# State space stage: 512-column projection pieces, state sums once for two units, and one of 16 dbu products on GpSimd

### Which function is being tuned?

```python
xs = _cross_scan(x)                       # row order, column order, and both reversed
x_dbl = jnp.einsum('bkdl,kcd->bkcl', xs, x_proj_weight)
dts, Bs, Cs = (x_dbl[:, :, :R], x_dbl[:, :, R:R + N], x_dbl[:, :, R + N:])
dts = jnp.einsum('bkrl,kdr->bkdl', dts, dt_projs_weight)
A = -jnp.exp(A_logs).reshape(K, D, N)
dt = jax.nn.softplus(dts + dt_projs_bias[None, :, :, None])

def step(h, inp):                         # along L, from h = 0
    dtt, ut, bt, ct = inp
    dA = jnp.exp(dtt[..., None] * A)
    h = h * dA + (dtt * ut)[..., None] * bt[:, :, None, :]
    y = jnp.einsum('bkdn,bkn->bkd', h, ct)
    return (h, y)

ys = ys + Ds.reshape(K, D)[None, :, :, None] * u
y = _cross_merge(ys, H, W)                # then LayerNorm, GELU, and the later stages
```

### What does the change do?

Four things are changed in the state space stage. Projection pieces are 512 columns wide (with half as many pieces, and other slots). The sums of a pair of units are issued in one step for all columns, where before they were issued in two. For unit 12 of each 16 the product dbu is made by GpSimd, four units ahead, from a tile dtu_wide. A DMA fills that tile by reading 8 rows of dtu, which another DMA has stored to DRAM, 16 times over. There are four dbu buffers for three, the first scan inputs of a direction wait for the B half of bc alone, and the counts that engines wait for are adapted. Cut to its core:

```diff
@@ -28,6 +28,10 @@
 AT_REST, AT_LOGSUM, AT_SUM, AT_U = 0, 1, 3, 5
+POOL_AT = (12,)
+LEAD = 4
+POOL_UNITS = len(POOL_AT) * HALVES
+DVE_UNITS = BU - POOL_UNITS
 GROUP = 32
@@ -49,7 +53,22 @@
     return blk, pair, ki, 2 * ki + pair, s, cg
-def ssm_phase(nc, io, xy):
+def on_pool(u):
+    return u % HU in POOL_AT
+def pool_before(u):
+    return u // HU * len(POOL_AT) + sum(at < u % HU for at in POOL_AT)
+def dve_before(u):
+    return u - pool_before(u)
+def ssm_phase(nc, io, xy, dtu_copy):
     with ExitStack() as ctx:
@@ -91,7 +110,8 @@
         grp = [sb(f"grp{p}", [128, PARTS, HALF]) for p in range(2)]
-        dbu = [sb(f"dbu{i}", [128, L]) for i in range(3)]
+        dbu = [sb(f"dbu{i}", [128, L]) for i in range(LEAD)]
+        dtu_wide = sb("dtu_wide", [128, L])
         hst = [sb(f"hst{i}", [128, L]) for i in range(NH_ST)]
...
@@ -119,17 +140,17 @@
         def bc_jobs(nb, k, *slots):
-            return [(slot, ("bc", nb, k, *divmod(n, 2))) for n, slot in enumerate(slots, 4 - len(slots))]
+            return [((slot, slot + 1), ("bc", nb, k, *divmod(n, 2))) for n, slot in enumerate(slots)]
         def z_jobs(h, first):
-            return [(first, ("z", h, 0)), (first + 4, ("z", h, 1))]
+            return [((first,), ("z", h, 0)), ((first + 4,), ("z", h, 1))]
         SLOT_JOBS = sorted(
-            [job for h in range(2, HALVES + 2) for job in z_jobs(h, (h - 1) * 2 * HU - 7)]
-            + bc_jobs(0, 1, 1, 5, 9, 13) + bc_jobs(0, 3, 17, 21, 31, 35)
-            + [(133, ("dts", 1, 0)), (137, ("dts", 1, 1))]
-            + bc_jobs(1, 0, 145, 149, 159, 163) + bc_jobs(1, 2, 167, 171, 175, 179))
+            [job for h in range(HALVES) for job in z_jobs(h + 2, 2 * HU * h + 25)]
+            + bc_jobs(0, 1, 1, 5, 9, 13) + bc_jobs(0, 3, 17, 21, 33, 37)
+            + [((133, 134), ("dts", 1, 0)), ((137, 138), ("dts", 1, 1))]
+            + bc_jobs(1, 0, 145, 149, 161, 165) + bc_jobs(1, 2, 169, 173, 177, 181))
         FIRST_JOBS = [("dts", 0, 0), ("dts", 0, 1), ("z", 0, 0), ("z", 0, 1)] + [
@@ -137,15 +158,15 @@
         def pieces(job):
-            return [(0, q) for q in range(2)] if job[0] == "z" else [(i, q) for q in range(2) for i in range(2)]
+            return 1 if job[0] == "z" else 2
         def ahead(job):
-            return job[0] != "z" and job[1] == 1 or job[0] == "z" and job[1] >= HALVES
-        def sum_steps(p):
-            return (2 * p + 5, 2 * p + 6) if p % (UNITS // 2) == 0 else (2 * p + 4, 2 * p + 5)
+            return job[1] >= HALVES if job[0] == "z" else job[1] == 1
+        def sum_step(p):
+            return 2 * p + 5 if p % (UNITS // 2) == 0 else 2 * p + 4
         def prep_at(img, u, at, has_next):
@@ -200,35 +221,61 @@
                     sp.dma_start(udup[i * BLK:(i + 1) * BLK, :], src).then_inc(u_loaded, DMA)
-            def stack(prep, pair):
-                for t, ready, loaded, q0 in ((spR, dt_done, dt_loaded, 0), (spE, dtu_done, dtu_loaded, 2)):
-                    sp.wait_ge(ready, prep + 1)
-                    for part in range(PARTS):
-                        for half in range(2):
-                            q = q0 + half
-                            sp.dma_start(grp[pair][q * GROUP:(q + 1) * GROUP, part, :],
-                                         t[part * GROUP:(part + 1) * GROUP, half * HALF:(half + 1) * HALF]).then_inc(loaded, DMA)
+            def group_dma(t, prep, pair, half, part, q, loaded):
+                sp.dma_start(grp[pair][q * GROUP:(q + 1) * GROUP, part, :],
+                             t[part * GROUP:(part + 1) * GROUP, half * HALF:(half + 1) * HALF]).then_inc(loaded, DMA)
+            def group_dt(prep, pair):
+                sp.wait_ge(dt_done, prep + 1)
+                for part in range(PARTS):
+                    for half in range(2):
+                        group_dma(spR, prep, pair, half, part, half, dt_loaded)
+            def group_dtu(prep, pair):
+                sp.wait_ge(dtu_done, prep + 1)
+                sp.dma_start(dtu_copy[pair], spE[:]).then_inc(dtu_stored, DMA)
+                for part in range(PARTS):
+                    for half in range(2):
+                        group_dma(spE, prep, pair, half, part, 2 + half, dtu_loaded)
+                    if part == 1:
+                        sp.wait_ge(dtu_stored, (prep + 1) * DMA)
+            def widen(b, u):
+                _, pair, ki, _, s, cg = unit(u)
+                if not (isinstance(b, int) and b * BU + u == POOL_AT[0]):
+                    sp.wait_ge(pool_dbu_done, b * POOL_UNITS + pool_before(u))
+                r0 = ki * BLK + cg * GROUP + s * D8
+                sp.dma_start(dtu_wide[:],
+                             dtu_copy[pair, r0:r0 + D8, :].unsqueeze(0).to_broadcast([NS, D8, L])).then_inc(wide_loaded, DMA)
             sp.wait_ge(s_xn, 2)
             load_u(0, 0, 0)
-            stack(0, 0)
+            group_dt(0, 0)
+            group_dtu(0, 0)
+            widen(0, POOL_AT[0])
             def body(b, has_next):
                 for h in range(HALVES):
-                    if h == HALVES - 1 and not has_next:
-                        break
                     blk, pair = divmod(h, 2)
-                    if pair == 1:
+                    more = h < HALVES - 1 or has_next
+                    prep = b * HALVES + h + 1
+                    if pair == 1 and more:
                         sp.wait_ge(dtu_done, b * HALVES + h + 1)
...
                         load_u(nb, nblk, b * NBLK + blk + 1)
-                    stack(b * HALVES + h + 1, 1 - pair)
+                    if more:
+                        group_dt(prep, 1 - pair)
+                    if more:
+                        group_dtu(prep, 1 - pair)
+                        if h < HALVES - 1:
+                            widen(b, (h + 1) * HU + POOL_AT[0])
+                        else:
+                            widen(b + 1, POOL_AT[0])
@@ -261,12 +308,12 @@
             pe.wait_ge(s_xn, 2)
-            def x_cols(i, b, k, part):
+            def x_cols(i, b, k, half):
                 v = xy[i][:, bass.ds(b * L, L)]
                 if k % 2 == 0:
-                    return v[:, part * (HALF // 2):(part + 1) * (HALF // 2)]
-                return rows(v)[:, part * (WW // 4):(part + 1) * (WW // 4), :]
+                    return v[:, half * HALF:(half + 1) * HALF]
+                return rows(v)[:, half * (WW // 2):(half + 1) * (WW // 2), :]
             def z_copied(b, job):
@@ -279,25 +326,21 @@
             def z_piece(b, job, n, bank=pz):
-                i, q = pieces(job)[n]
-                out = bank[:, q * (HALF // 2):(q + 1) * (HALF // 2)]
                 kind, half = job[0], job[-1]
+                cols = slice(half * HALF, (half + 1) * HALF)
                 if kind == "dts":
-                    mm = nc.tensor.matmul(out, wr[i][:].rearrange("p a r -> p (a r)"), x_cols(i, b + job[1], 0, 2 * half + q),
-                                          start=(i == 0), stop=(i == 1))
+                    mm = nc.tensor.matmul(bank[:, :], wr[n][:].rearrange("p a r -> p (a r)"), x_cols(n, b + job[1], 0, half),
+                                          start=(n == 0), stop=(n == 1))
                 elif kind == "z":
...
                     blk, pair = divmod(h, 2)
-                    if n == 0:
-                        pe.wait_ge(dts_ready, img * 2 + 2)
-                    part = 2 * half + q
-                    mm = nc.tensor.matmul(out, wz[:, pair, blk, :, :],
-                                          dts[pair][:, part * (HALF // 2):(part + 1) * (HALF // 2)], start=True, stop=True)
+                    pe.wait_ge(dts_ready, img * 2 + 2)
+                    mm = nc.tensor.matmul(bank[:, :], wz[:, pair, blk, :, :], dts[pair][:, cols], start=True, stop=True)
                 else:
                     _, nb, k, j, _ = job
-                    mm = nc.tensor.matmul(out, wbc[i][:, k, j, :, :], x_cols(i, b + nb, k, 2 * half + q),
-                                          start=(i == 0), stop=(i == 1))
-                if n == len(pieces(job)) - 1:
+                    mm = nc.tensor.matmul(bank[:, :], wbc[n][:, k, j, :, :], x_cols(n, b + nb, k, half),
+                                          start=(n == 0), stop=(n == 1))
+                if n == pieces(job) - 1:
                     mm.then_inc(z_full, 1)
@@ -324,10 +367,10 @@
                 last.then_inc(dtu_bcast, 1)
-            def sums(b, p, q):
+            def sums(b, p):
                 blk, pair, _, _, s, _ = unit(2 * p)
-                if p % (UNITS // 2) == 0 and q == 0:
+                if p % (UNITS // 2) == 0:
                     pe.wait_ge(u_loaded, (b * NBLK + blk + 1) * 2 * DMA)
@@ -336,20 +379,17 @@
                                              udup[:, half * HALF:(half + 1) * HALF], start=True, stop=False)
-                if q == 0:
-                    pe.wait_ge(hc_done, ONE + b * BU + 2 * p + 2)
+                pe.wait_ge(hc_done, ONE + b * BU + 2 * p + 2)
                 for half in range(2):
...
```

(88 more changed lines are left out.)

### Where does the old version spend its time?

How to read it: one execution, slowest core, us unless ns; L and a number is a source line. 1 busy time by engine, 2 the same in 40 slices (tenths; PEclk the granted TensorE clock), 3 DMA queues, 4 the chain that set the end, 5 groups by cost and what they waited for, 6 DMA issues and landing times. The chain is left out here.

```text
span 2617.1 us, 30246 instructions
## 1 busy us (share of the span) xinstructions
PE 2247.3 (86%) x11010; PEld 884.1 (34%) x11010; DVE 1706.4 (65%) x1328; ACT 1013.6 (39%) x1155; POOL 1171.6 (45%) x499
## 2 busy tenths in 40 slices
PE   7986789867898678986757889999988899999998
PEld 3321222211222113221111245445431455555554
DVE  4699999999999999999997644554543311111111
ACT  2344454454444544444434344444432311212111
POOL 0588887888888888888883010000001200000000
PEclk9999999999999999998899699999985999999999
DMA  3101011010110101101002142322403011010100
GB/s 87 25 17 25 20 38 26 17 25 17 37 31 17 25 17 33 33 17 25 17 17 66 44 95 57 81 65 57 107 14 101 11 52 48 25 48 24 46 26 12
DMA packets 46397, 101.08 MB, mean 39 GB/s; under 512 B 14312, under 2 KB 15272, under 8 KB 45864
## 3 DMA queue, kind: packets, MB, share of 16 engines
q1 hardware_dynamic: 46248, 99.16, 14.9%
HBM read 32.99 MB, written 9.50 MB: 16 GB/s over the span
## 5 line engine op out<-in xcount | busy, mean ns | idle before, releaser
L664 POOL TENSOR_TENSOR hc<-hst,bc 128x1024 f32<-128x1024 f32 x384 | 902.8, 2360 | 244.0 <-DVE hst L612 214.8
L612 DVE TENSOR_TENSOR_SCAN hst<-pda,dbu 128x1024 f32<-128x1024 f32 x384 | 875.0, 2279 | 12.3 <-DVE dbu L603 10.3
L312 PE MATMUL pda<-grp,sel 32*128 32x512 f32 x1536 | 457.7, 672 | 276.9 <-DVE dbu L603 276.0
L476 ACT ACTIVATE pda<-pda,a_neg 128x1024 f32<-128x1024 f32 x384 | 417.5, 1087 | 587.8 <-PE pda L312 587.4
L603 DVE TENSOR_TENSOR dbu<-pdtu,bc 128x1024 f32<-128x1024 f32 x384 | 461.6, 1202 | 56.3 <-PE pdtu L323 55.0
L323 PE MATMUL pdtu<-grp,sel 32*128 32x512 f32 x1536 | 458.0, 674 | 0.0
L349 PE MATMUL py<-hc,ssum 128*32 128x256 f32 x3072 | 344.4, 521 | 3.3 <-POOL hc L664 3.0
L1627 DVE SCALAR_TENSOR_TENSOR termA<-pA,b,gA 128x1024 f32<-128x1024 f32 x16 | 20.6, 1285 | 462.7 <-PE pB L1492 450.6
L312 PEld LDWEIGHTS pda<-grp,sel 32*128 32x128 f32 x1536 | 120.8, 191 | 539.3 <-DVE dbu L603 480.0
L1534 ACT ACTIVATE hid<-ph,b 128x1024 f32<-128x1024 f32 x96 | 107.0, 1115 | 450.9 <-PE ph L1476 450.9
L298 PE MATMUL pz<-xy,wbc 128*128 (+1 forms) x480 | 228.7, 565 | 0.0
(11 more groups left out here) (203 smaller groups left out, 2381.3 us busy)
## 6 DMA issues: line engine op xcount, KB each, us to landing
grp<-spR SPq DMA_DIRECT2D x192, 64.0 KB, 2.0
grp<-spE SPq DMA_DIRECT2D x192, 64.0 KB, 2.0
stack<-hi SPq DMA_DIRECT2D x64, 128.0 KB, 2.4
stack<-lo SPq DMA_DIRECT2D x64, 128.0 KB, 2.4
gA<-gates_scratch SPq DMA_DIRECT2D x16, 512.0 KB, 4.3
udup<-xy SPq DMA_DIRECT2D x24, 256.0 KB, 3.6
stack<-hb SPq DMA_DIRECT2D x32, 128.0 KB, 2.4
stack<-lb SPq DMA_DIRECT2D x32, 128.0 KB, 2.4
```

Of the source, the lines that this page charges most:

```text
L312: last = nc.tensor.matmul(pda[u % 2][:, half * HALF:(half + 1) * HALF], sel[r:r + GROUP, 2 * s + half, :], grp[pair][r:r + GROUP, 2 * ki + ...
L476: nc.scalar.activation(pda[u % 2][:], pda[u % 2][:], ACT.Exp, scale=a_neg[:, g:g + 1]).then_inc(decay_done, 1)
L612: nc.vector.tensor_tensor_scan(o(hst[u % NH_ST]), o(pda[u % 2]), o(dbu[u % 3]), 0.0, ALU.mult, ALU.add).then_inc(scan_done, 1)
L664: nc.gpsimd.tensor_tensor(hc[u % N_HC][:], hst[u % NH_ST][:], bc[:, k, 1, :], ALU.mult).then_inc(hc_done, 1)
```

### How long did it take before?

| what | value |
|---|---|
| time, median of 3 runs | 2635.57 us (2619.87 to 2637.6) |
| profiled execution: its own time, and its span | 2618.86 us, 2617.1 us |
| busy over the span: PE, DVE, ACT, POOL | 2247.3, 1706.4, 1013.6, 1171.6 us |
| busy from 300 to 500 us: PE, DVE, ACT, POOL | 176.79, 192.41, 101.41, 170.74 us |
| busy from 1600 to 2620 us: PE, DVE, ACT, POOL | 974.82, 295.81, 298.51, 40.23 us |
| granted TensorE clock, mean | 0.954 |

### What was predicted before the run?

VectorE was taken to bound the state space stage; 19.7 us from products moved to GpSimd and 12 us from shorter waits for TensorE, together about 32 us, take 2635.6 to 2604 us, range 2586 to 2626 us.

### Did it help?

Run time went up by 0.72%.

The changed kernel takes 2649.4 us (median of 6 runs, 2638.49 to 2651.65), the kernel before in the same comparison 2628.03 us (6 runs). The ratio is 1.0072, with a 95% interval of [1.0043, 1.0101]: it is slower by 0.7%, where 2604 us was forecast.

What follows compares the result with a forecast made beforehand.

Steps and rivals of the forecast that it cites:

- VectorE bounds the stage: State space stage, about 83 to 1401 us: VectorE sets the time, with one dbu product and one scan for each of 384 units.
- Wider pieces and bunched sums win 12 us of VectorE's waits, as columns stay and fixed cost falls: TensorE's order in the state space stage: fewer switches, less fixed cost, saving an estimated third of VectorE's 34.7 us of waits.
- The sums once for two units cost nothing: TensorE in the state space stage: sums once per pair were counted only as fewer switches and less fixed cost, no loss.
- 24 products on GpSimd win 24 x 0.82 = 19.7 us: VectorE, unit 12 of each 16: without a product between, two scans start 2.49 us apart instead of 3.31.
- GpSimd could hold up the scans: Rival in the stage: each product added on in-order GpSimd delays scans 2.36 us; 37 us more, 2673 us; slower by over 1%: 0.07.
- Nothing behind the stage changes: After the state space stage: the prediction names no change there; all of its 32 us comes from within the stage.

### Why was the prediction wrong?

The main cause of the slower time is where the 512-column projection pieces were put, not what they cost. For each unit TensorE spreads dt over the partitions, and VectorE's work on the unit waits for that spread. Two pieces make one job (a projection for half of the positions). They came to stand between the same two spreads, without a spread between them: 3.86 us in one stretch for pieces of the strided operand, which reads positions in column order. That put 4.86 us between two spreads where VectorE needs 3.31 us for a unit, and the next gap of 2.58 us gave nothing back, since VectorE's next product waits for the spread and the spread for the product before. With nothing changed but these jobs moved by one slot, so that a spread stands between their two pieces, the kernel took 2607.87 us in place of 2649.4, and all of that difference lies among the units (1294.4 us from the first scan to the last, for 1335.7). The wide pieces alone, put into the kernel before with the same placing, made it slower by 1.3% (2656.24 us), at a clock of 0.96 in the stage for 0.97 before.

Point by point:

- *VectorE bounds the stage.* That held on the whole: it is busy 1208 of 1285 us there (85 to 1370 us) after the change. But the forecast treated TensorE as a source of short waits that only get shorter. In the stretches with strided projections TensorE had been the slower one already: there units took 3.72 us before, where VectorE alone needs 3.31.
- *Wider pieces and bunched sums win 12 us of VectorE's waits, as columns stay and fixed cost falls.* This is the step that failed, in its sign. A sum over TensorE's work says nothing of the gaps between spreads, and those decide. VectorE's waits within the stage went from 36.6 to 75.2 us. The base was misread too: the 12 us were a third of 34.7 us, and 10.3 us of these were taken for waits of the scan for its own product, late because of TensorE. In the trace of the kernel before each of these 22 scans starts within 0.1 us of the end of ScalarE's decay, which runs right behind other work of ScalarE, 21 times a step of softplus (lines below). Neither wider pieces nor bunched sums take anything from that work. The fixed cost did fall where nothing had to alternate: at the start, where the first projections run in a row, the first scan came 6.1 us earlier.

```profile
142.78 1.20 DVE L603 TENSOR_TENSOR dbu<-pdtu,bc 128x1024 f32<-128x1024 f32 x1
145.29 1.15 ACT L470 ACTIVATE spW<-spW,minus_one 128x1024 f32<-128x1024 f32 x1
146.35 1.07 ACT L476 ACTIVATE pda<-pda,a_neg 128x1024 f32<-128x1024 f32 x1
147.51 2.29 DVE L612 TENSOR_TENSOR_SCAN hst<-pda,dbu 128x1024 f32<-128x1024 f32 x1 [0.22 <-DVE dbu L603]
```

- *The sums once for two units cost nothing.* Implied, and wrong: put alone into the kernel before, they made it 0.6% slower (2643.21 us). Every other gap between spreads was now empty of sums, and the granted clock in the stage fell from 0.97 to 0.88 of 2.4 GHz. An extra product of constants in the empty gaps took the clock to 0.94 and brought the time among the units back to 1316.5 us, against 1326.1 without it and 1315.6 before the change. So there it was the clock, by one profile of each kernel; the time of the kernel fell to 2634.81 us. The Trainium skill, "TensorE: Matmul & The Clock Gate", section "What's actually happening", has the same rule: a gate passes on clock pulses by how busy the array has been, and activity releases the throttle. The trace agrees, with 0.88 against 0.94.
- *24 products on GpSimd win 24 x 0.82 = 19.7 us.* This term was too large. In the changed kernel the step from unit 10's scan to unit 11's is 2.57 us on the mean, for 3.38 before: 0.81 us, as forecast. But the step behind it is 3.62 us for 3.38, so over both some 14 us were won. With the GpSimd part put alone into the kernel before, the step is 2.80 us (0.58 us less, again 14 us), as unit 11's scan waited for its decay 11.6 us in all, where 24 x 0.21 = 5 us had been counted. And that kernel took 2631.48 us, no different from the kernel before, and was only 3.4 us faster among the units in its profile. Most of the rest, 6.9 us, was lost at units 44 to 48 of two of the four images: TensorE, idle for 2.01 and 1.82 us at the unit without a product, went on at a clock of 0.50 just as the next dt projections were due, and those units took up to 4.9 us each. In the other two images it was idle there for 1.77 and 2.00 us, and went on at 1.00; why the clock fell in two of them is not shown. With the pieces placed well, all parts together do win 18.7 us of the 32 forecast, against the 2626.61 us of the kernel before beside it.
- *GpSimd could hold up the scans.* The rival that was named, 2673 us, didn't happen: VectorE waited for GpSimd nowhere in the stage, and GpSimd still idled 204.6 us ahead of its hc products.
- *Nothing behind the stage changes.* Implied. In the profiled pair the last scan starts 14.0 us later than before. The norm stage behind it took 114.4 us for 98.4, with the same instructions: its first products ran 14.40 us for 8.50. The kernels with the sums alone and with the pieces alone were profiled in their fastest run each, and had 98.4 and 98.3 us there; the others had 114 to 116.4. The profiled run of the kernel before (2618.86 us) was likewise 9 us below its median of 2628.03 us. So this part differs from run to run, and how much of the 21 us between the medians it makes up is not settled. Nor is it settled why it falls to one level or the other.

What stays open besides: with the pieces placed well the kernel still won 18.7 us and not 32. In its profile the last scan starts 27.0 us earlier than in that of the kernel before (1371.82 us for 1398.82), but its norm stage took 114.3 us for 98.4. So a good part of what is missing may lie in the norm stage, which only the profiled run of each kernel shows. It was supposed that spreads at half clock take the rest. But with an extra product of constants in its idle gaps that kernel's clock rose from 0.90 to 0.94, while VectorE's waits stayed at 38.2 us (36.7) and the time at 2606.91 us.

### What carries over to other kernels?

When an engine has a deadline in each turn of a loop (here a spread for each unit), place side work by the longest stretch between two deadlines, not by its sum: a piece twice as long at the same total broke the loop, and moving it by one slot was worth 41 us. Read such a schedule from the order of the instructions, not from the numbers of the slots, as two slots with neighbouring numbers can have nothing between them. And before work is taken off or bunched on TensorE, look whether the emptier stretch lowers its granted clock for what comes next, and whether a higher one would win time: it did in the kernel with the bunched sums alone (0.88 to 0.94), and not in the one with well-placed pieces (0.90 to 0.94).

### What did the runs show of the hardware?

- A projection piece with the strided operand (elements 128 bytes apart) of 512 columns took 1.89 us from its start to that of the next product with the granted clock at 1.00 (425.50 to 427.39 us in the kernel with pieces on either side of a spread), and 2.00 us at 0.50 (431.66 to 433.66 us in the changed kernel): it hardly depends on the clock, while the spreads of a unit take 2.0 us at 0.50 for 1.1 at 1.00. The Trainium skill, "SBUF — State Buffer", section "Door 1: The DMA port swizzle", states that each access that crosses into a new line of 16 bytes pays a penalty. The trace fits: pieces of 256 columns took 1.04 us from start to start with this operand, and 0.63 us with adjacent elements, at a clock of 1.00.
- More work on TensorE made a kernel faster: in the one with bunched sums, products that nothing reads took the ratio to the kernel before from 1.0064 [1.0044, 1.0085] to 1.0022 [1.0003, 1.004].
- A wait of TensorE of some 2 us doesn't settle its clock: in the kernel with the GpSimd part alone four such waits at the same unit, of 1.77, 2.00, 2.01 and 1.82 us, were followed by 20 us at 1.00, 1.00, 0.50 and 0.51.
